# A graph network's hops: one word for ring place and section columns, and updates that alternate with minimum searches

### Which function is being tuned?

```python
agg = entity_emb
for _ in range(3):
    h = agg[head]; t = agg[tail]
    left = h @ q_w
    right = jnp.tanh(rel * t @ k_w)
    att = jnp.sum(left * right, axis=1)
    seg_max = jax.ops.segment_max(att, head, num_segments=n)
    e = jnp.exp(att - seg_max[head])
    w = e / jax.ops.segment_sum(e, head, num_segments=n)[head]
    msg = w[:, None] * rel * t
    summed = jax.ops.segment_sum(msg, head, num_segments=n)
    agg = summed / jnp.maximum(cnt, 1.0)[:, None]
    agg = agg / jnp.maximum(jnp.linalg.norm(agg, axis=1, keepdims=True), 1e-12)
    out = out + agg + entity_emb
```

### Which lines change?

A word now holds a tile's place in the ring, shifted left by 13, and the section's first column. The section columns in it are those of the group that `update` takes in the same step (7 groups back, in hop 0 five against `product`), so one load for two groups serves both. The counts of landed transfers are no longer loaded: one tile number is loaded for eight groups, and the counts are worked out in registers as if each slot took a new tile. `update` and `least` become one function, in which each of the four updates is followed by one search; in hops 1 and 2 the searches so stand ahead of `falling`. The preparation writes the two rows of words.

```diff
-                def update(s, lag):
-                    q = load_two_groups(s, mybir.EngineType.DVE, wide_row, (z.sections - 1) * WIDE, lag, wides_held)
...
+                def update_beside_least(s, lag, lag_least):
+                    e, adds, finds = s.e, s.live(lag), s.live(lag_least)
+                    if adds:
+                        words = words_held[s.i % 2 * GROUP:s.i % 2 * GROUP + GROUP]
+                        q = [nc.s_assert_within(word & ((1 << PLACE_AT) - 1), 0, (z.sections - 1) * WIDE,
+                                                skip_runtime_bounds_check_because="a section's columns") for word in words]
                         s.wait_ge((s_sums, done(lag)))
-                        for t in range(GROUP):
+                    for t in range(GROUP):
+                        if adds:
                             if t:
                                 s.wait_ge((s_added_in[t - 1], done(lag)))
                             to = acc[:, bass.ds(q[t], WIDE)]
...
+                        if finds:
+                            g2, g8 = s.slot(lag_least, 2), s.slot(lag_least, RING)
+                            if not t:
+                                s.wait_ge((s_att, done(lag_least)), apart=True)
+                            last = e.tensor_tensor_reduce(att[:, g2, t, :], bank[b_att][:, t * P:t * P + P], mask_in(g8)[:, t, :],
+                                                          1.0, START, ALU.add, ALU.min, tile_low[:, g2, t:t + 1])
+                    if finds:
+                        last.then_inc(s_min.h, 1)
+
+                def landed_until(s, lag):
+
+                    e, k, (even, odd, capped) = s.e, (s.i - lag) % TURN, landed_in_block
+                    if k == 0:
+                        _, (tile,) = nc.values_load_multi_w_load_instructions(
+                            tile_row_of[:, bass.ds(s.at(lambda i: GROUP * (i - lag)), 1)], engines=[mybir.EngineType.DVE],
+                            min_val=0, max_val=z.dense_tiles - 1, skip_runtime_bounds_check_because="a tile's number")
+                        for r, more in ((even, GROUP - 1), (odd, 2 * GROUP - 1)):
+                            e.reg_alu(r, tile, more, ALU.add)
+                            e.reg_alu(r, r, 3, ALU.arith_shift_right)
+                            e.reg_alu(r, r, 16 * GROUP, ALU.mult)
+                            e.reg_add(r, r, tails_base)
+                        e.reg_add(even, even, 16 * GROUP)
+                    counts = (even, odd) if k % 2 == 0 else (odd, even)
+                    for n, (to, of, past) in enumerate(zip(until_landed, counts, (k % 2 * 16 * GROUP, 0))):
+                        e.reg_alu(capped, of, 16 * GROUP * (k // 2) + past, ALU.add)
+                        e.reg_alu(capped, capped, tails_base + 16 * GROUP * ceil((z.dense_groups - n) / 2), ALU.min)
+                        e.reg_alu(to, capped, tails_base, ALU.max)
 
                 def product(s, lag):
-                    words = load_pair_words(s, mybir.EngineType.DVE, lag, words_held)
+                    words = load_words(s, word_row, lag, words_held)
                     if s.live(lag):
-                        e, g8, places, landed = s.e, s.slot(lag, RING), *words
-                        for r, count in zip(until_landed, landed):
-                            e.reg_alu(r, count, 1, ALU.max)
+                        e, g8 = s.e, s.slot(lag, RING)
+                        landed_until(s, lag)
...
                         for t in range(GROUP):
-                            last = e.tensor_tensor(rt[:, g8, t, 0:z.D], of[:, t, :], tails_flat[:, bass.ds(places[t], z.D)], ALU.mult)
+                            at = nc.s_assert_within((words[t] >> PLACE_AT) * z.D, 0, (TAILS * GROUP - 1) * z.D,
+                                                    skip_runtime_bounds_check_because="a tile's place in the ring")
+                            last = e.tensor_tensor(rt[:, g8, t, 0:z.D], of[:, t, :], tails_flat[:, bass.ds(at, z.D)], ALU.mult)
...
                         running(s, 5)
                         falling(s, 5)
-                        update(s, 7)
-                        least(s, 4)
+                        update_beside_least(s, 7, 4)
                     else:
                         product(s, 0)
-                        update(s, 7)
+                        update_beside_least(s, 7, 3)
                         falling(s, 4)
-                        least(s, 3)
                         running(s, 3)
```

More of the change, by code:

```diff
@@ L35 @@
 FAR = 2048
-PAIR = 12
+PLACE_AT = 13
 IN_BLOCK = P // GROUP
@@ L684, in gnn_two_layers @@
         slot_others = tables[:, 3 * z.slot_tiles:].bitcast(I32)
-        words_at = PAIR * z.slot_groups // 2
+        words_at = z.slot_tiles + GROUP * 8
         visit_rows = tables[:, 0:words_at].bitcast(I32)
-        column_row, wide_row, pair_row = visit_rows[0:1, 0:z.slot_tiles], visit_rows[32:33, 0:z.slot_tiles], visit_rows[64:65, :]
+        column_row, tile_row_of = visit_rows[0:1, 0:z.slot_tiles], visit_rows[32:33, 0:z.slot_tiles]
+        word_rows = ((5, visit_rows[64:65, :]), (7, visit_rows[96:97, :]))
         begun_by = tables[:, words_at:words_at + z.slot_tiles // 2].bitcast(BF16)
@@ L691, in gnn_two_layers @@
         spare_at = dense_at + z.dense_tiles
-        assert PAIR * z.slot_groups // 2 >= z.slot_tiles and spare_at + 2 * BANK + GROUP * P <= 4 * z.slot_tiles
+        assert spare_at + 2 * BANK + GROUP * P <= 4 * z.slot_tiles
+        assert (z.sections - 1) * WIDE < 1 << PLACE_AT and TAILS * GROUP << PLACE_AT < 1 << 24
         tails_base = 16 * z.slot_tiles // RING
@@ L768, in load_sections, with load_words @@
             return values
-        def load_pair_words(s, e_type, lag, held):
-            if s.i % 2 == 0 and s.live(lag):
+        def load_words(s, word_row, lag, held):
+            if s.i % 2 == 0 and s.i >= lag:
                 _, held[:] = nc.values_load_multi_w_load_instructions(
[L773 to L779, removed]
+                    word_row[:, bass.ds(s.at(lambda i: GROUP * (i - lag)), 2 * GROUP)], engines=[mybir.EngineType.DVE],
+                    min_val=0, max_val=TAILS * GROUP << PLACE_AT, skip_runtime_bounds_check_because="a place in a ring beside a count of sections")
+            return held[s.i % 2 * GROUP:s.i % 2 * GROUP + GROUP]
         def load_two_groups(s, e_type, at_section, most, lag, held):
@@ L1737, in _ @@
                         e.activation(column_row[:, stretch(a)], bank[k + 4][0:1, 0:n], ACT.Copy, scale=float(P))
-                        e.activation(wide_row[:, stretch(a)], bank[k + 4][0:1, 0:n], ACT.Copy, scale=float(WIDE))
+                        e.activation(tile_row_of[:, stretch(a)], bank[k + 4][H // 2:H // 2 + 1, 0:n], ACT.Copy)
+                        for r in (H, H + H // 2):
+                            last = e.activation(low_of[r:r + 1, stretch(a)], bank[k + 4][0:1, 0:n], ACT.Copy, scale=float(WIDE))
+                    last.then_inc(s_left.h, 1)
                     e.wait_ge(s_across.h, 1)
@@ L1801, in tiles_hot @@
                         e.tensor_copy(tile_int[:, 0, :], visit_tile).then_inc(s_cut.h, 1)
-                        e.tensor_scalar(tile_int[:, 1, :], visit_tile, float(GROUP), None, ALU.add).then_inc(s_cut.h, 1)
-                        e.wait_ge(s_cut.h, 10)
+                        e.wait_ge(s_cut.h, 9)
                         e.scalar_tensor_tensor(tile_hot, spread[:, 0:spread_over].unsqueeze(1).to_broadcast([P, z.sblocks, spread_over]), 1.0,
@@ L1806, in tiles_hot @@
                         e.tensor_scalar(tile_parts[:, 0, :], tile_int[:, 0, :], TAILS * GROUP - 1, None, ALU.bitwise_and).then_inc(s_cut.h, 1)
[L1807 to L1811, removed]
+                        e.tensor_copy(visit_words[:, :, H // 2], visit_tile)
+                        e.wait_ge(s_cut.h, 11)
+                        e.tensor_scalar(visit_words[:, :, H], tile_parts[:, 0, :], float(1 << PLACE_AT), None, ALU.mult)
+                        e.tensor_scalar(visit_words[:, :, H + H // 2], tile_parts[:, 0, :], float(1 << PLACE_AT), None, ALU.mult).then_inc(s_cut.h, 1)
                     def edge_counts():
@@ L1857, in _ @@
                     e.tensor_scalar(slot_high, tile_words[:, :, :], 16, None, ALU.arith_shift_right).then_inc(s_cut.h, 1)
-                    e.wait_ge(s_cut.h, 16)
+                    e.wait_ge(s_cut.h, 14)
                     e.scalar_tensor_tensor(tail, slot_low, -float(FIRST), valid, ALU.add, ALU.mult).then_inc(s_cut.h, 1)
-                    e.wait_ge(s_cut.h, 17)
+                    e.wait_ge(s_cut.h, 15)
                     e.tensor_scalar(slot_low, slot_high, 7, None, ALU.arith_shift_right).then_inc(s_cut.h, 1)
                     e.tensor_scalar(slot_high, slot_high, P - 1, None, ALU.bitwise_and).then_inc(s_cut.h, 1)
-                    e.wait_ge(s_cut.h, 19)
+                    e.wait_ge(s_cut.h, 17)
```

(35 more changed lines are left out.)

### What did one profiled run look like?

One profiled execution on the slowest core, in us unless ns is written; L12 is line 12 of the kernel. 1 busy time (PEld: TensorE's weight loads), 2 busy tenths in 40 slices (PEclk: granted clock), 3 DMA queues, 4 the chain that ended last, 5 costly groups with the idle time before them and its releaser, 6 DMA issues. The chain is left out here.

```text
span 9322.9 us, 211621 instructions
## 1 busy us (share of the span) xinstructions
PE 7333.7 (79%) x47184; PEld 5505.1 (59%) x47184; DVE 6765.5 (73%) x31661; ACT 6056.4 (65%) x15292; POOL 6233.7 (67%) x6574
## 2 busy tenths in 40 slices
PE   5777777776999999999967777777776777777775
PEld 4555555555666666666656556556555566656664
DVE  7888888886777777777766666666666666666667
ACT  4888888886556555555556666666665666666664
POOL 5777777776666666666547777777736777777772
PEclk7777777777999999999989999999998999999998
DMA  3222222222666666666656666666645566666663
GB/s 85 54 54 54 54 53 54 53 53 80 207 205 208 206 207 207 204 207 208 195 149 173 171 174 171 172 173 172 173 130 169 172 171 172 172 172 172 172 171 108
DMA packets 1174625, 1388.71 MB, mean 149 GB/s; under 512 B 212603, under 2 KB 880028, under 8 KB 1174028
## 3 DMA queue, kind: packets, MB, share of 16 engines
q1 hardware_dynamic: 963382, 949.73, 32.2%
q0 software_dynamic: 210448, 433.19, 19.4%
q10 hardware_dynamic: 480, 2.48, 0.1%
HBM read 874.50 MB, written 182.91 MB: 113 GB/s over the span
## 5 line engine op out<-in xcount | busy, mean ns | idle before, releaser
L749 POOL DMA_INDIRECT tails<-node_rows,tables x4836 | 4562.1, 943 | 2331.1 <-issue 1390.6
L2186 ACT ACTIVATE att<-att,low 128x128 f32<-128x128 f32 x4992 | 1594.7, 390 | 1365.1 <-DVE low L2057 1261.4
L2026 DVE SCALAR_TENSOR_TENSOR acc<-acc,fade,banks 128x129 f32 x4992 | 1739.6, 348 | 940.4 <-issue 434.0
L711 POOL DMA_INDIRECT l_rows<-in_x_dram,l_idx x1664 | 1597.4, 960 | 507.2 <-issue 479.7
L2137 PE MATMUL banks<-rt,weight_t 128*128 128x129 f32 x9984 | 1562.8, 290 | 457.5 <-DVE acc L2026 428.7
L2040 DVE TENSOR_TENSOR rt<-banks,tails 128x128 f32<-128x128 f32 x4992 | 1103.4, 284 | 917.8 <-DMA tails<-node_rows,tables 722.2
L2137 PEld LDWEIGHTS banks<-rt,weight_t 128*128 128x128 f32 x9984 | 1290.4, 195 | 667.4 <-issue 431.9
L2122 PE MATMUL banks<-tables,k_sb 128*128 128x512 f32 x2496 | 1376.1, 635 | 10.8 <-ACT right L2164 10.1
L2107 PE MATMUL banks<-right,window 128*128 128x128 f32 x9984 | 1356.7, 279 | 26.7
L2128 PE MATMUL banks<-ident,rt 128*128 128x128 f32 x4992 | 796.6, 282 | 698.5 <-DVE rt L2040 501.2
L2107 PEld LDWEIGHTS banks<-right,window 128*128 128x128 f32 x9984 | 1234.4, 194 | 69.5 <-DVE tile_low L2048 65.1
(11 more groups left out here) (353 smaller groups left out, 9825.8 us busy)
## 6 DMA issues: line engine op xcount, KB each, us to landing
window<-qt SPq DMA_DIRECT2D x4992, 64.0 KB
agg<-pairs_kept SPq DMA_DIRECT2D x832, 384.0 KB
pairs_kept<-agg SPq DMA_DIRECT2D x416, 384.0 KB
rows_in<-tile_rows SPq DMA_DIRECT2D x208, 512.0 KB
tails<-node_rows,tables POOLq DMA_INDIRECT x4836
l_rows<-in_x_dram,l_idx POOLq DMA_INDIRECT x1664
node_rows<-agg SPq DMA_DIRECT2D x4, 1024.0 KB, 6.0
out_dram<-result SPq DMA_DIRECT2D x3, 1024.0 KB
```

The source lines that it names most:

```text
L711: e.indirect_dma_start(out=rows[:, g, t, :], out_offset=None, in_=of, in_offset=bass.IndirectOffsetOnAxis(ap=idx[:, b, first + t:first + t ...
L749: e.indirect_dma_start(out=rows[:, g % TAILS, t, :], out_offset=None, in_=of, in_offset=bass.IndirectOffsetOnAxis(ap=dense_others[:, at:at ...
L2026: e.scalar_tensor_tensor(to, to, fade[:, g8, t:t + 1], bank[b_acc + t // 2][:, t % 2 * WIDE:t % 2 * WIDE + WIDE], ALU.mult, ALU.add).then_ ...
L2186: last = s.e.activation(weight[:, g2, t, :], att[:, g2, t, :], ACT.Exp, scale=-1.0, bias=low[:, g8, t + 1:t + 2])
```

### How fast was the old version?

| what | value |
|---|---|
| time, median of 3 (lowest to highest) | 9330.32 us (9323.24 to 9330.53) |
| profiled execution: its time, its span | 9324.86 us, 9322.9 us |
| busy, share of the span | PE 79%, VectorE 73%, ScalarE 65%, GpSimd 67% |
| stretch 2000 to 4600 us (hop 0): busy | PE 2311.86, VectorE 1860.10, ScalarE 1579.37, GpSimd 1716.95 us; PE clock 0.97 |
| stretch 4700 to 6900 us (hop 1): busy | PE 1687.35, VectorE 1506.38, ScalarE 1380.18, GpSimd 1520.64 us; PE clock 0.95 |
| groups done from 2400 to 4200 us, and from 5000 to 6600 us | 315, 300 |

### Did it help?

Faster: a run takes 1.3% less time than it did.

The changed kernel takes 9206.7 us (median of four runs, 9201.81 to 9218.13) against 9327.56 us before; the ratio is 0.9873, 95% interval 0.9855 to 0.989. It is faster, by a third of what was forecast, and the time lies above the range.

The account below looks back on a forecast made before the run. VectorE was taken to set the pace, with TensorE and GpSimd limiting how much of its gain reaches the end. 9330 - 216 (hops 1 and 2) - 171 (hop 0) + 5 (preparation) = 8948; predicted 8950 us, range 8800 to 9170.

Parts of the forecast that it names:

- VectorE sets the pace of the three hops: In hops 0, 1 and 2 VectorE's program was taken to set the pace; it would gain about 0.6 us a group.
- 0.4 us a group from the alternation: Between VectorE's dependent updates: four take 1.78 us against 1.39 us of work; filling the gaps was to save 0.4 us.
- 0.5 us a group from the loads of words: Before VectorE's products and updates: waits read as mostly loads, 1.01 to 1.53 us a group; about 0.5 us was to be saved.
- 0.3 us for register operations: On VectorE: some twenty unpriced operations a group for masks, shifts and counts, many behind the arithmetic; 0.3 us allowed as exposed.
- Hop 0 held at 5.3 us a group by TensorE: Hop 0: TensorE works 89% of 5.71 us a group, so 5.1; 5.3 was expected, saving 171 us.
- Hops 1 and 2 at 5.07 us a group: Hops 1 and 2: from 5.33 us a group to 5.07, with GpSimd's gathers allowing no less than 4.96; 216 us saved.
- The way to the slower side: On VectorE: register operations outweigh loads, updates behind searches delay weighting; 0.1 us net a group, 9455 us; slower had chance 0.08.

### Why was the prediction wrong?

**The main cause of the miss: code placement, a term that the forecast put at nothing without a reason.** It took it that VectorE's loops come back to their heads after the change as fast as before. But the change makes these loops longer (in hops 1 and 2 from 275 to 310 instructions) and moves all code behind them. In hops 1 and 2 the loop then lay so that a part of it was fetched anew in every round of eight groups: the loop's head came 3.1 us (median) after its branch instead of 0.3 us, and in the stretch from 5000 to 6600 us the queue of instructions moved 192 packets of 8 KB in 36 rounds, where it had moved 11 in 38. With 70 instructions that only pass a semaphore long reached put ahead of the loop of hop 1, so that the loops of hops 1 and 2 lay 70 instructions later, the same kernel took 8860.3 us, and with 128 of them 9220.0 us, against 9206.7 us as it was. So the change with its loops well placed is worth 4.9%, and some 350 us of it were lost to the place. The forecast of 8950 us was for a kernel whose loops come back fast, and it was 1% above that one. This nearness is partly luck: by the lengths of the rounds, hop 0 gained 297 us there where 171 were forecast, and hops 1 and 2 gained 189 where 216 were.

The runs show the wait, 3.1 us against 0.3 us, and that the place decides. They do not show how instructions are fetched. A packet of the queue of instructions had 8.2 KB, and a move by 128 instructions gave back the same loss, 9220.0 against 9206.7 us; so the measurement speaks for places that repeat after 128 instructions. If one packet brings 128 of them, it has 8.2 KB / 128, about 64 bytes, for each; that is an estimate from these two numbers.

**VectorE sets the pace of the three hops: right for the kernel before.** With updates and searches alternating and nothing else changed, the kernel took 8905.0 instead of 9321.2 us, with no work taken from any engine.

**0.4 us a group from the alternation, as searches fill the gaps between dependent updates: too low in hop 0.** Alone it made a round of hop 0 41.20 instead of 45.82 us, 0.58 us a group. VectorE's idle time before updates and products fell by 0.39 us a group (1.53 to 1.13), which is the step that was forecast. Its busy time fell by another 0.17 us (4.12 to 3.94), as updates and searches overlap: in the changed kernel a search starts 0.09 us before the update ahead of it ends. In hops 1 and 2 the alternation alone was worth 0.21 and 0.22 us a group.

**0.5 us a group from the loads of words, less 0.3 us for register operations: the net of 0.2 us was too high.** With the new words and counts alone, updates and searches standing as before the change, in loops that come back fast, the kernel took 9255.2 us; a round of hop 0 took 45.06 instead of 45.82 us, 0.1 us a group, and one of hop 1 42.29 instead of 42.68 us. The loads themselves were not mis-sized. In hop 1 a load of 12 words (median 1142 ns) and one of 8 (818 ns) for two groups became one of 8 (710 ns), and one of a single word (536 ns) for eight groups: 0.98 us a group became 0.42, an estimate from these medians. So not 0.3 but 0.4 to 0.5 us a group of what the loads gave back was used up. One part of it is known: the mask of each word, 40 ns, came between dependent updates, and in hop 0 the median gap there grew from 0.13 to 0.20 us, 0.2 us a group. Before the products the shorter load saved nothing that shows: 0.66 us of idle time a group stand there with the words alone, 0.63 before. The rest was not taken apart; in the same stretch of hop 0 VectorE's busy time rose by 0.1 us a group, and TensorE's granted clock was 0.98 where it had been 1.00. With searches between the updates the mask leaves no gap: in hop 0 of the changed kernel 12.4 us of idle time stand before 1444 updates. On top of the alternation the words bring 8905.0 - 8860.3 = 45 us, less than the spread of the runs of the alternation alone (8865 to 8918 us; with both 8851 to 8863).

**Hop 0 held at 5.3 us a group by TensorE: wrong.** It came to 39.95 / 8 = 4.99 us. I had taken TensorE's busy time a group, 89% of 5.71 us, for its least time. Busy time a group itself fell, from 1646.82 / 315 = 5.23 to 1761.24 / 360 = 4.89 us, at a granted clock of 1.00 both times, as the stretches show (stretch, its length, then busy us of PE, weight loads, VectorE, ScalarE and GpSimd, PE clock, DMA share, GB/s). Before:

```profile
2400.00:4200.00 1800.00, 1646.82 (x10690) 1182.44 (x10689) 1297.62 (x6919) 1073.91 (x2827) 1185.57 (x1257) 1.00 0.69 206
```

After:

```profile
2400.00:4200.00 1800.00, 1761.24 (x12256) 1324.38 (x12255) 1516.33 (x7932) 1233.88 (x3247) 1332.69 (x1410) 1.00 0.78 235
```

The same work showed less busy time once TensorE stood idle less, so a busy time read with gaps in it was no floor here. Hop 0 gained 305 us where 171 were forecast. What holds it at 4.99 us is open: TensorE was busy 98% of the stretch, and GpSimd's gathers followed each other after 1.28 us on average, near the 1.25 us of most of them.

**Hops 1 and 2 at 5.07 us a group, just above GpSimd's gathers at 4.96: the time was right but for the place, the floor was not.** With the loops moved by 70 instructions a group took 40.78 / 8 = 5.10 and 40.94 / 8 = 5.12 us; as they lay it was 44.37 / 8 = 5.55 us in hop 1, slower than the 5.33 us before. That is 182 us lost where 216 were forecast to be gained. The floor of 4.96 us counted four gathers of 1.24 us a group, but a hop has 1612 gathers in 416 groups, which makes 4.8 us. And in the moved kernel the last gather of hop 1 started 74 us ahead of the last product (6495.4 and 6569.5 us), nearly the 16 groups that the ring holds, so the gathers were not what this hop waited for at its end.

**The way to the slower side** that was named, register operations dearer than the loads and weighting held back by updates behind searches, was not what happened. The words alone still gained 0.7%. TensorE does wait for the updates, 188.7 us in the stretch from 5000 to 6600 us, but it waits 236.2 us for them in the kernel with its loops moved by 70 instructions, whose rounds are 3.6 us shorter.

### What carries over to other kernels?

When an edit changes the length of a long loop, look at the queue of instructions in the DMA view and at the time from the loop's branch to its first instruction: here 5.3 packets a round, where there had been 11 in 38 rounds, came with 3.1 us instead of 0.3 us at the branch. Where they rise like that, move the loop before judging the edit; here 70 instructions of spent waits ahead of the loop were worth 3.8%. And put independent work between operations that depend on each other: that alone brought 4.6%, while saving register loads alone brought 0.7%.

### What did the runs show of the hardware?

- The length of a loop alone did not decide, its place did: a loop of 334 instructions (hop 0 of the changed kernel) came back to its head in 0.3 us, one of 275 (hop 1 of the kernel before, moved by 94 instructions) in 3.2 to 4.6 us. All loops seen fit one reading, an estimate from their places that no run shows by itself: with blocks of 128 instructions, the loops that touch three came back in 0.3 to 0.4 us, with 0.3 packets a round, and those that touch four in 2.9 to 4.8 us, with 5.3 packets a round. Counted in the traces, with the loops moved by 70, 94, 128 and 164 instructions among them, there are twelve different places; if the instructions lie in memory in the order in which they ran, blocks of 126 to 133 instructions fit them all, and blocks of 64 or of 256 do not, with any count. Where a block begins had to be fitted for this.
- The loss is more than the branch. In the kernel before, with its loop of hop 1 moved by 94 instructions, a round grew by 5.1 us, with 3.3 us of it at the branch (median 3.6 against 0.3 us). Another 0.9 us stood between the second and the third product behind it, which before followed each other after 0.2 us and now after 1.1 us. The fetch goes on inside the loop: in hop 1 of the changed kernel packets start about 1, 4, 7, 26 and 43 us after the branch, in a round of 44 us.
- The profile books this time elsewhere: at one branch of the changed kernel 5.54 us stand as a wait for gathers, where in the kernel with its loops moved by 70 instructions the same place took 2.56 us, in which words are loaded. Only the sequencer's own records show the branch. The loads were booked so too: in hop 1 of the kernel before the waits "for gathers" came 138 times in 300 groups, once for almost every load of words, and a load took 1142 ns.
- TensorE's clock does not explain the loss. In hop 1 (5000 to 6600 us) its mean granted share of full speed was 0.92 after the change, 0.98 with the loops moved by 70 instructions, 0.96 before, and 0.88 in the kernel before with its loop moved by 94; TensorE stood up to 4.4 us once a round where it was 0.92. But in hop 2 of the changed kernel (7400 to 8700 us) it was 0.96, as before the change (0.95), and the rounds were as long as in hop 1, 44.47 against 44.37 us.
